# Second attention of a two-layer block: q for two batches in products of 512 columns

## The chip, the core and the metric

The kernel runs on one core of one Trainium2 chip. The metric is the device time of one execution in microseconds (us), the median of several runs. On the core PE is the engine of the matrix products, ACT the scalar engine, DVE the vector engine, POOL the GpSimd engine; SP issues the DMAs.

## What is computed

`x` is 4 batches of 256 rows of 512 numbers, `ctx_4096` 4 batches of 64 rows. Two layers run one after the other, each a cross attention and a feed-forward net; the change is in the second layer's attention. The reference, cut:

```python
def _L1_xattn_ref(hidden_states, cross_attention_states, attention_mask, ...):
    q = (hidden_states @ q_proj_w.T).reshape(B, Q, 32, 128).transpose(0, 2, 1, 3)
    k = (cross_attention_states @ k_proj_w.T).reshape(B, KV, 8, 128).transpose(0, 2, 1, 3)
    v = (cross_attention_states @ v_proj_w.T).reshape(B, KV, 8, 128).transpose(0, 2, 1, 3)
    q = rmsnorm(q, q_norm_w)
    k, v = jnp.repeat(k, 4, axis=1), jnp.repeat(v, 4, axis=1)
    k = rmsnorm(k, k_norm_w)
    scores = jnp.einsum('bhqd,bhkd->bhqk', q, k) * scale + attention_mask
    attn = softmax(scores)
    out = jnp.einsum('bhqk,bhkd->bqhd', attn, v)
    return out.reshape(B, Q, 32 * 128) @ o_proj_w.T
x = x + tanh(g_xattn[0]) * xattn0(layernorm(x), ctx); x = x + tanh(g_ffn[0]) * ffn0(layernorm(x))
x = x + tanh(g_xattn[1]) * xattn1(layernorm(x), ctx); x = x + tanh(g_ffn[1]) * ffn1(layernorm(x))
```

## The kernel before

Everything stays in the core's memory; only weights stream in, through a ring of four `stage` slots of 512 KB (and `kv_stage`). Precision comes from splitting: each operand is a rounded high part (`_hi`, fp32r, written by ACT) and the rest (`_lo`, DVE's or POOL's subtraction), and a product is three passes, hi x hi, hi x lo, lo x hi (`project`, line 512). So each product's result in one of the eight banks of the accumulator is read twice, by ACT for hi and then by DVE for lo, before the bank may be written again.

The order of the work of every engine is written out by hand, one function per engine (`pe_...`, `ac_...`, `ve_...`, `po_...`), and each runs strictly in that order, with semaphores between engines. The second attention has 32 heads in 8 groups of 4 heads that share one k and v head. Its loop runs over passes `jj` (0 to 3), each two groups; a pass has 8 units `i`, a unit being one group and one batch. Three passes run whole (`last` False); of the fourth four units run in the loop, the rest in `pe_tail1` and its fellows, mixed with the start of the feed-forward net. A unit of PE (`pe_unit1`, line 1611) is:

- `pe_p1T`: four transposes of the normalised probabilities `prob1n` of this unit into `t1_bank`;
- `pe_s1(i + 2, 0)` and later `(i + 2, 1)`: scores of the unit after next, two heads each. The moving operand holds k and, beside it, q itself (`kq`), whose diagonal gives the norm of q;
- `pe_vw`, twice: v times the output weights, "value products", into the single bank `w1_bank`; the next one waits for `b_wlo` of the last;
- `pe_q1(i + 3, 0)` and `(i + 3, 1)`: q of two heads each for the unit three ahead, 24 products of 256 columns, into `bank_a` or `bank_b`;
- `pe_o1`, twice: the output products of 128 rows each into the single bank `o1_bank`; each waits until DVE has added the last one into `x_sb` (`ve_add1`, line 1963);
- some units have a job more for the next group, in `t1_bank`: `pe_v1` in units 1 and 5 (12 products of 256), `pe_krow` in unit 2 (24), `pe_kT` in units 4 and 6 (two transposes; the next unit's transposes wait for its low part, `b_klo`).

ACT copies each of these to its high part, makes exp (`ac_exp1`) and the high parts of the weights: `ac_wkv1` in units 0 (wk) and 3 (wv), `ac_wq1` in units 0, 4 (part 0) and 1, 5 (part 1), `ac_wo1` in units 1, 5 (part 0) and 2, 6 (part 1). q takes two copies of ACT, `q1T_hi` and twice its value. POOL (`po_unit1`, line 2141) does, in this order: subtract the maximum from the logits of unit i + 1 (sub); the low part of wk, wv, wq part 1 or wo part 1 where the unit has one; `prob1n` of unit i + 1 (norm); the low part of wq or wo part 0; the q norm of unit i + 2 (rms, a power), its product with the logits, and the mask. DVE (`ve_unit1`, line 1993) begins a unit with the maximum over the logits of unit i + 1, which waits for that mask, then the low part of the transposed probabilities (`p1T_lo`), the scores' diagonal and sum, and so on. For instance:

```python
def pe_p1T(pe, jj, i, last):
    pe.wait_ge(b_norm, nth(jj, i) + 1)
    ...
    if i - 1 in KT_UNITS and not last:
        pe.wait_ge(b_klo, 2 * jj + 3 + KT_UNITS.index(i - 1))
```

Of the kernel before, what the change touches and what calls it, by code (L numbers as in the profile page):

```python
# [60 lines left out]
def flamingo_two_layers(nc, x, ctxT, mask, g_xattn, g_ffn, wq0, wk0, wv0, wo0, wg0T, wu0T, wd0T,  # L61
# [12 lines left out]
    with ctx:  # L74
# [1430 lines left out]
        def pe_q1(pe, jj, i, part):  # L1505

            b = i % BATCH
            if b == 0:
                pe.wait_ge(b_wq_lo, group(jj, i) * 2 + part + 1)
            for hh in range(2):  # L1510
                mm = project(pe, (bank_a, bank_b)[part][:, hh * SEQ:(hh + 1) * SEQ],
                             (lambda k: wq1_hi[:, part, k, hh * HD:(hh + 1) * HD],
                              lambda k: wq1_lo[:, part, k, hh * HD:(hh + 1) * HD]),
                             (lambda k: xT_hi[:, k, b * SEQ:(b + 1) * SEQ], lambda k: xT_lo[:, k, b * SEQ:(b + 1) * SEQ]))
            mm.then_inc(b_q, 1)
# [862 lines left out]
```

## Time and profile before

| | |
|---|---|
| median of 3 runs | 1522.57 us (1521.68 to 1523.81) |
| the profiled execution's own time | 1521.96 us |
| its span, first to last instruction | 1519.9 us |
| PE busy (share of the span) | 1503.8 us (99%) |
| DVE, ACT, POOL busy | 1054.2, 801.3, 516.8 us (69%, 53%, 34%) |
| PE's share of the chain that ended last | 93% |
| granted clock of PE | 1.00 of full speed |

The profile is of one execution. An engine is busy while one of its instructions runs; products of PE overlap, so the time from one's start to the next's start is what a product costs, not its length. The chain that ended last is followed back from the last instruction to what released each step. The rows of the timeline used below have: start (us from the span's start), duration (us), engine, line of the kernel, operation, result <- operands, shapes, count, and in brackets the engine's idle time before it and who ended it.

### The profile page before, as it was taken

The numbers are of one execution on the slowest core, as the hardware profiler recorded it, in microseconds if no ns is written. First come the engines' busy times: TensorE is split into PE (matmuls) and PEld (weight loads), VectorE is DVE, ScalarE is ACT, GpSimd is POOL, SyncE is SP. The second block draws the span as 40 slices with busy tenths as digits, with TensorE's granted clock in tenths as the row PEclk, the third lists the DMA queues.
The fourth block names the chain that finished last, engine by engine and source line by source line (L and its number), as shares of the span: only waits on it lengthen the run. The fifth ranks groups of instructions, "written<-read, shape, count | busy, mean of one in ns | idle before, by whom it ended". The sixth has DMA issues, their size and how long they took to land.

```text
span 1519.9 us, 23310 instructions
## 1 busy us (share of the span) xinstructions
PE 1503.8 (99%) x8624; PEld 1325.0 (87%) x8624; DVE 1054.2 (69%) x2268; ACT 801.3 (53%) x1622; POOL 516.8 (34%) x397
## 2 busy tenths in 40 slices
PE   9999999999999999999999999999999999999999
PEld 8888888888888888888878888899999999987887
DVE  4787778867789677887841515888888788884233
ACT  6554455544455445554533334656656666665443
POOL 4121111211112111111344445767766775640000
PEclk9999999999999999999999999999999999999999
DMA  6000100001000000000133244111111210003332
GB/s 193 25 17 26 42 29 28 15 26 31 29 29 28 15 18 26 28 22 14 30 104 104 83 118 125 43 42 56 56 43 42 70 43 22 18 16 72 73 73 90
DMA packets 102489, 74.63 MB, mean 49 GB/s; under 512 B 33904, under 2 KB 89200, under 8 KB 102384
## 3 DMA queue, kind: packets, MB, share of 16 engines
q1 hardware_dynamic: 102384, 73.23, 16.6%
q8 instruction: 65, 1.06, 0.3%
q14 instruction: 40, 0.33, 0.1%
HBM read 71.12 MB, written 2.10 MB: 48 GB/s over the span
## 4 chain that ended last, share of the span: by engine, by line
PE 93%; DVE 3%; POOL 1%; ACT 1%; issue 1%; DMA 0%; POOLq 0%; DVEq 0%; ACTq 0%
PE bank_a L517 20%; PE bank_s L517 8%; PE bank_b L517 8%; PE bank_s L562 7%; PE bank_t L1586 6%; PE bank_b L626 6%; PE bank_t L626 6%; PE bank_t L1222 5%; PE bank_t L517 4%; PE bank_s L1541 4%; PE bank_t L599 3%; PE bank_t L1575 3%; PE bank_s L613 2%; PE bank_s L611 2%; PE bank_s L610 2%; PE bank_s L599 2%
## 5 line engine op out<-in xcount | busy, mean ns | idle before, releaser
L1112 POOL TENSOR_TENSOR prob<-prob,ones 128x256 f32<-128x256 f32 x64 | 39.3, 614 | 579.8 <-ACT prob L831 579.8
L517 PE MATMUL bank_a<-xT_hi,wq_hi 128*128 128x256 f32 (+1 forms) x504 | 168.9, 335 | 0.3 <-DVE qT_lo L967 0.2
L517 PE MATMUL bank_a<-xT_hi,wq_lo 128*128 128x256 f32 (+1 forms) x504 | 168.9, 335 | 0.0
L517 PE MATMUL bank_a<-xT_lo,wq_hi 128*128 128x256 f32 (+1 forms) x504 | 168.8, 335 | 0.0
L957 DVE TENSOR_REDUCE nmax<-bank_s 128x1 f32<-128x320 f32 x256 | 115.6, 485 | 71.2 <-PE bank_s L562 71.2
L831 ACT ACTIVATE prob<-bank_s,nmax 128x320 f32<-128x320 f32 x256 | 133.9, 535 | 27.2 <-DVE nmax L957 27.2
L886 ACT ACTIVATE oT_hi<-bank_s 128x512 fp32r<-128x512 f32 x62 | 37.1, 598 | 142.9 <-PE bank_s L613 142.9
L517 PEld LDWEIGHTS bank_a<-xT_hi,wq_hi 128*128 128x128 f32 x504 | 95.4, 189 | 12.1 <-issue 0.9
L517 PEld LDWEIGHTS bank_a<-xT_lo,wq_hi 128*128 128x128 f32 x504 | 95.5, 189 | 11.0
L517 PEld LDWEIGHTS bank_a<-xT_hi,wq_lo 128*128 128x128 f32 x504 | 95.5, 189 | 9.7
L985 DVE SCALAR_TENSOR_TENSOR x_sb<-bank_b,gain,x_sb 128x512 f32<-128x512 f32 x128 | 94.9, 741 | 0.4 <-PE bank_b L626 0.3
L985 DVE SCALAR_TENSOR_TENSOR x_sb<-bank_t,gain,x_sb 128x512 f32<-128x512 f32 x128 | 94.9, 741 | 0.0
L1960 DVE TENSOR_TENSOR vw_lo<-bank_t,vw_hi 64x512 fp32r<-64x512 f32 x128 | 87.4, 683 | 2.0
L517 PE MATMUL bank_s<-xT_hi,gu_hi 128*128 128x512 f32 (+1 forms) x224 | 86.2, 386 | 1.9 <-DVE xT_lo L496 1.9
L1317 ACT ACTIVATE h_hi<-h 128x512 fp32r<-128x512 f32 x49 | 31.0, 632 | 105.5 <-DVE h L1367 54.3
L517 PE MATMUL bank_s<-xT_lo,gu_hi 128*128 128x512 f32 (+1 forms) x224 | 86.0, 385 | 0.0
L1000 DVE TENSOR_TENSOR oT_lo<-bank_s,oT_hi 128x512 fp32r<-128x512 f32 x62 | 42.9, 691 | 60.5 <-ACT oT_hi L886 60.5
L1085 POOL TENSOR_TENSOR gu_lo<-stage,gu_hi 128x1024 fp32r<-128x1024 f32 x22 | 52.8, 2398 | 90.2 <-ACT gu_hi L1294 90.2
L1745 ACT ACTIVATE vw_hi<-bank_t 64x512 fp32r<-64x512 f32 x128 | 75.7, 591 | 13.4 <-PE bank_t L1575 11.3
L992 DVE TENSOR_TENSOR pT_lo<-bank_t,pT_hi 128x512 fp32r<-128x512 f32 x124 | 80.0, 685 | 1.9
L1085 POOL TENSOR_TENSOR wq_lo<-stage,wq_hi 128x1024 fp32r<-128x1024 f32 x32 | 76.9, 2405 | 12.5 <-ACT wq_hi L807 12.3
L882 ACT ACTIVATE pT_hi<-bank_s 128x512 fp32r<-128x512 f32 x62 | 37.1, 598 | 83.1 <-PE bank_s L599 83.1
(339 smaller groups left out, 4876.8 us busy)
## 6 DMA issues: line engine op xcount, KB each, us to landing
stage<-in_wq SPq DMA_DIRECT2D x16, 512.0 KB, 3.9
stage<-in_wo SPq DMA_DIRECT2D x16, 512.0 KB, 3.4
stage<-in_wq1T SPq DMA_DIRECT2D x16, 512.0 KB, 3.6
stage<-in_wo1T SPq DMA_DIRECT2D x16, 512.0 KB, 3.6
stage<-in_wg0T SPq DMA_DIRECT2D x22, 256.0 KB, 3.0
stage<-in_wu0T SPq DMA_DIRECT2D x22, 256.0 KB, 3.4
stage<-in_wd0T SPq DMA_DIRECT2D x22, 256.0 KB, 3.5
stage<-in_wg1T SPq DMA_DIRECT2D x28, 128.0 KB, 2.4
```

The source lines that it names most:

```text
L517: mm = pe.matmul(out_ap, a(c), b(c), start=first and c == chunks[0] and n == 0, stop=last and c == chunks[-1] and n == len(passes) - 1)
L562: mm = pe.matmul(bank_s[j % 2][:, 0:KVL0], q[:, s, q0:q0 + P], kk[:, b, :], start=n == 0, stop=n == 2)
L599: mm = pe.transpose(pT_bank_of(i, step, last)[:, j * P:(j + 1) * P], pT_chunk(i, j, c), ident[:, :])
L626: mm = pe.matmul(wo_bank[c][:, :], o[:, q0:q0 + P], w[:, par, hh, :], start=n == 0, stop=n == 2)
L831: ac.activation(prob[:, i % 2, j, 0:KVL0], bank_s[j % 2][:, 0:KVL0], ACT.Exp, bias=nmax[:, j:j + 1], accum_out=rsum[:, i % 2, j:j + 1]).th ...
L957: ve.tensor_reduce(nmax[:, j:j + 1], bank_s[j % 2][:, 0:KVL0], AX_X, ALU.max, negate=True).then_inc(a_max, 1)
L985: ve.scalar_tensor_tensor(out=x_sb[:, t, :], in0=wo_bank[c][:, :], scalar=gain[:, i % 2, j:j + 1], in1=x_sb[:, t, :], op0=ALU.mult, op1=AL ...
L992: ve.tensor_tensor(pT_lo[:, c, :], bank[:, :], f32(pT_hi[:, c, :]), ALU.subtract).then_inc(a_tlo, 1)
L1085: po.tensor_tensor(dst, src, f32(hi), ALU.subtract).then_inc(done, 1)
L1222: mm = pe.matmul(ffn_acc[n][q][:, :], t[h][:, par, q * P:(q + 1) * P], t[w][:, par, :], start=f == 0 and k == 0, stop=f == nf - 1 and k == ...
L1586: mm = pe.matmul(o1_bank[:, :], p[:, hp, c * P:(c + 1) * P], w[:, i // 2 % 2, i % 2, hp, :], start=hp == 0 and k == 0, stop=hp == 1 and k ...
L1960: ve.tensor_tensor(vw_lo[rows, a, b, c, :], w1_bank[rows, :], f32(vw_hi[rows, a, b, c, :]), ALU.subtract).then_inc(b_wlo, 1)
```

## The change

q of the second attention is made for two batches at once. A job `(p, h)` is head `h` of pair `p` (two units of neighbouring batches, 16 pairs in all): 12 products of 512 columns into `bank_a` (even heads) or `bank_b` (odd heads). It waits until the job two before has left its bank (`b_qlo`). Jobs are numbered one after the other (`job`), and scores wait for the job of their second head. In the loop an odd unit has jobs 0, 1 and 2 of a pair, an even unit job 3, which the second scores of that unit need. In the even units ACT does exp and the job's two copies right after the first scores, ahead of the weights' high parts and of the value product; DVE does the sum of exp (`ve_rec1`) and the job's low part ahead of the value product's. Ahead of the loop stand seven jobs (six pieces before); in the tail one job (two pieces before). q's buffers are twice as wide; to make room, `ad_row`, `tgad` and `ln_out` lie over buffers of the second attention, wk1 is placed so that `ln_out` covers it, and the odd units' transposed probabilities of the tail lie in wv1. The diff, cut; the functions of DVE change as those of ACT do.

```diff
@@ buffers
-        VW, Q1, L1, K1 = 8 * DM, GH1 * SEQ, TB * GH1 * CTX, 2 * BATCH * 2 * CTX
+        VW, Q1, L1, K1 = 8 * DM, GH1 * 2 * SEQ, TB * GH1 * CTX, 2 * BATCH * 2 * CTX
-        q1T_lo = sb(r1, "q1T_lo", [P, GH1, SEQ], F32R)
+        q1T_lo = sb(r1, "q1T_lo", [P, GH1, 2 * SEQ], F32R)
...
+        sb(r2, "behind_rows", [P, 2 * VW + K1 + 3 * Q1 + 4 * L1 + WQ1 + WO1 + WKV1 + V1 + KR])
+        ad_row = sb(r2, "ad_row", [P, DM])
+        tgad = sb(r2, "tgad", [P, DM])
+        ln_out = sb(r2, "ln_out", [P, 4, DM])
@@ pe_q1
+        def job(p, h):
+            return GH1 * p + h + 1
+
+        def pe_q1(pe, p, h):
+            g, part, hh, n = p // 2, h // 2, h % 2, job(p, h)
+            pe.wait_ge(b_wq_lo, g * 2 + part + 1)
+            if n > 2:
+                pe.wait_ge(b_qlo, n - 2)
+            cols = slice(p % 2 * 2 * SEQ, (p % 2 + 1) * 2 * SEQ)
+            project(pe, (bank_a, bank_b)[hh][:, :],
+                    (lambda k: wq1_hi[:, part, k, hh * HD:(hh + 1) * HD],
+                     lambda k: wq1_lo[:, part, k, hh * HD:(hh + 1) * HD]),
+                    (lambda k: xT_hi[:, k, cols], lambda k: xT_lo[:, k, cols])).then_inc(b_q, 1)
@@ pe_s1
-            pe.wait_ge(b_qlo, n + 1)
-            pe.wait_ge(b_q2, n + 1)
+            done = job(nth(jj, i) // 2, 2 * part + 1)
+            pe.wait_ge(b_qlo, done)
+            pe.wait_ge(b_q2, done)
@@ pe_unit1
+            ahead2, odd, p = not (last and i + 2 >= UNITS1), i % 2, (nth(jj, i) + 3) // 2
             pe_p1T(pe, jj, i, last)
             if ahead2:
                 pe_s1(pe, jj, i + 2, 0)
+            if not odd:
+                pe_q1(pe, p, 3)
+            if ahead2:
                 pe_vw(pe, jj, i // 2 + 1, i % 2 * 2)
-            if ahead3:
-                pe_q1(pe, jj, i + 3, 0)
+            if odd:
+                pe_q1(pe, p, 0)
             pe_o1(pe, jj, i, 0)
...
             pe_o1(pe, jj, i, 1)
-            if ahead3:
-                pe_q1(pe, jj, i + 3, 1)
+            if odd:
+                pe_q1(pe, p, 1)
+                pe_q1(pe, p, 2)
@@ pe_tail1
             pe_s1(pe, jj, 6, 0)
+            pe_q1(pe, 4 * jj + 3, 3)
             pe_vw(pe, jj, 3, 0)
-            pe_q1(pe, jj, 7, 0)
...
             pe_o1(pe, jj, 4, 1)
-            pe_q1(pe, jj, 7, 1)
@@ ac_unit1
             if ahead2:
                 ac_cross(ac, jj, i + 2, 0)
+            if not odd:
+                ac_exp1(ac, jj, i + 1)
+                ac_q1(ac, p, 3)
             if i == WK_UNIT and not last:
...
             if ahead2:
                 ac_vw(ac, jj, i // 2 + 1, i % 2 * 2)
-            if not (last and i + 1 >= UNITS1):
-                ac_exp1(ac, jj, i + 1)
-            if ahead3:
-                ac_q1(ac, jj, i + 3, 0)
+            if odd:
+                if not (last and i + 1 >= UNITS1):
+                    ac_exp1(ac, jj, i + 1)
+                ac_q1(ac, p, 0)
```

How this moves the instructions, at two places. ACT in unit 0 of a pass, from the copy of the first scores to that of the second (`wk_hi` and `wq_hi` are weights' high parts, `kq<-bank` and `kq<-kq` the two copies of q, `prob<-logit` the exp). Before:

```order
L1759 ACTIVATE logit<-bank_s 128x2x128 [waits b_scores,b_exp]
L807 ACTIVATE wk_hi<-kv_stage 128x1024 [waits kv_stage_loaded,b_krow]
L1745 ACTIVATE vw_hi<-bank_t 64x512 [waits b_vw]
L1745 ACTIVATE vw_hi<-bank_t 64x512
L1765 ACTIVATE prob<-logit 128x512 [waits b_norm,b_sub]
L1721 ACTIVATE kq<-bank_a 128x512 [waits b_q]
L1725 ACTIVATE kq<-kq 128x512 [waits b_q_hi]
L807 ACTIVATE wq_hi<-stage 128x1024 [waits b_q,stage_loaded0]
L1759 ACTIVATE logit<-bank_s 128x2x128 [waits b_scores]
```

After:

```order
L1766 ACTIVATE logit<-bank_s 128x2x128 [waits b_scores,b_exp]
L1772 ACTIVATE prob<-logit 128x512 [waits b_norm,b_sub]
L1735 ACTIVATE kq<-bank_b 128x512 [waits b_q]
L1737 ACTIVATE kq<-kq 128x512 [waits b_q_hi]
L812 ACTIVATE wk_hi<-kv_stage 128x1024 [waits kv_stage_loaded,b_krow]
L1752 ACTIVATE vw_hi<-bank_t 64x512 [waits b_vw]
L1752 ACTIVATE vw_hi<-bank_t 64x512
L812 ACTIVATE wq_hi<-stage 128x1024 [waits b_q,stage_loaded0]
L1766 ACTIVATE logit<-bank_s 128x2x128 [waits b_scores]
```

Exp and q's copies moved from behind `vw_hi` to ahead of `wk_hi` and `vw_hi`.

PE from the last output product of unit 4 to the next unit's transposes. Before, the last three of 24 q products stand between (`bank_b<-xT,wq`):

```order
L517 MATMUL bank_b<-xT_hi,wq_hi 128x256
L517 MATMUL bank_b<-xT_lo,wq_hi 128x256
L517 MATMUL bank_b<-xT_hi,wq_lo 128x256
L1559 MATMUL bank_t<-ident,prob1n 128x128 [waits b_k_lo,b_norm]
L1559 MATMUL bank_t<-ident,prob1n 128x128 x3
```

After:

```order
L1618 MATMUL bank_t<-ident,k_row 128x128 [waits b_k_normed]
L1618 MATMUL bank_t<-ident,k_row 128x128
L1596 MATMUL bank_t<-vw_hi,p1T_hi 128x512 [waits b_acc]
L1596 MATMUL bank_t<-vw_lo,p1T_hi 128x512
L1596 MATMUL bank_t<-vw_hi,p1T_lo 128x512
L1596 MATMUL bank_t<-vw_hi,p1T_hi 128x512
L1596 MATMUL bank_t<-vw_lo,p1T_hi 128x512
L1596 MATMUL bank_t<-vw_hi,p1T_lo 128x512
L1569 MATMUL bank_t<-ident,prob1n 128x128 [waits b_k_lo,b_norm]
L1569 MATMUL bank_t<-ident,prob1n 128x128 x3
```

The transposes that wait for kT's low part now follow the output product directly; no q product is left behind it in an even unit.

## Rows read from the trace of the kernel before

**Rows 1.** The page: busy time, share of the span and instructions of each engine.
```profile
PE 1503.8 (99%) x8624; PEld 1325.0 (87%) x8624; DVE 1054.2 (69%) x2268; ACT 801.3 (53%) x1622; POOL 516.8 (34%) x397
```

**Rows 2.** Busy times by stage: one pass of the second attention's loop.
```profile
core 0: us, PE busy (x) PEld busy (x) DVE busy (x) ACT busy (x) POOL busy (x), PEclk, DMA share, GB/s
...
1174.00:1278.00 104.00, 104.00 (x741) 97.76 (x740) 87.38 (x257) 64.80 (x114) 73.44 (x52) 1.00 0.16 47
```

**Rows 3.** Timeline of PE, unit 0 of the third pass: start, duration, work.
```profile
1174.28 0.60 PE L1559 MATMUL bank_t<-ident,prob1n 128*128 128x128 f32 x4
1174.64 0.36 PE L1541 MATMUL bank_s<-kq 128*128 128x256 f32 x1
...
1175.68 0.40 PE L1575 MATMUL bank_t<-wo_hi,v_hi 128*128 128x512 f32 x1
...
1176.38 0.28 PE L517 MATMUL bank_a<-xT_hi,wq_hi 128*128 128x256 f32 x1
...
1179.24 0.40 PE L1586 MATMUL bank_t<-vw_hi,p1T_hi 128*128 128x512 f32 x1
...
1180.63 0.28 PE L1541 MATMUL bank_s<-kq 128*128 128x256 f32 x1
...
1181.58 0.40 PE L1575 MATMUL bank_t<-wo_hi,v_hi 128*128 128x512 f32 x1
...
1182.28 0.40 PE L1586 MATMUL bank_t<-vw_hi,p1T_hi 128*128 128x512 f32 x1
...
1186.53 0.60 PE L1559 MATMUL bank_t<-ident,prob1n 128*128 128x128 f32 x4
```

**Rows 4.** Timeline of PE in the first attention: a stretch of six q products.
```profile
504.06 0.39 PE L517 MATMUL bank_a<-xT_hi,wq_hi 128*128 128x512 f32 x1
...
505.42 0.39 PE L606 MATMUL bank_s<-pT_hi,v_hi 128*128 128x512 f32 x1
```

**Rows 5.** Timeline of ACT, the same unit.
```profile
1174.48 0.60 ACT L1721 ACTIVATE kq<-bank_b 128x512 fp32r<-128x512 f32 x1 [3.04 <-PE bank_b L517]
1175.12 0.63 ACT L1725 ACTIVATE kq<-kq 128x512 fp32r<-128x512 f32 x1
...
1176.39 1.06 ACT L807 ACTIVATE wk_hi<-kv_stage 128x1024 fp32r<-128x1024 f32 x1
1177.34 1.20 ACT L1745 ACTIVATE vw_hi<-bank_t 64x512 fp32r<-64x512 f32 x2
1178.57 0.63 ACT L1765 ACTIVATE prob<-logit 128x512 f32<-128x512 f32 x1
```

**Rows 6.** Timeline of DVE, the same unit and the next one's first wait.
```profile
1176.32 0.68 DVE L1925 TENSOR_TENSOR p1T_lo<-bank_t,p1T_hi 128x512 fp32r<-128x512 f32 x1
...
1178.20 1.40 DVE L1960 TENSOR_TENSOR vw_lo<-bank_t,vw_hi 64x512 fp32r<-64x512 f32 x2
...
1181.19 0.74 DVE L1966 SCALAR_TENSOR_TENSOR x_sb<-bank_t,tg,x_sb 128x512 f32<-128x512 f32 x1
...
1188.42 0.69 DVE L1947 TENSOR_REDUCE mx<-logit 128x8 f32<-128x512 f32 x1 [0.37 <-POOL logit L2118]
```

**Rows 7.** Timeline of DVE in unit 4: kT's low part.
```profile
1238.79 0.48 DVE L1988 SCALAR_TENSOR_TENSOR kq<-bank_t,kscale,kq 128x256 fp32r<-128x256 f32 x1
```

**Rows 8.** Timeline of POOL, unit 0.
```profile
1176.48 1.05 POOL L2122 TENSOR_TENSOR logit<-logit,mx 128x512 f32<-128x512 f32 x1 [0.84 <-DVE mx L1947]
1177.54 2.41 POOL L1085 TENSOR_TENSOR wk_lo<-kv_stage,wk_hi 128x1024 fp32r<-128x1024 f32 x1
1180.63 1.05 POOL L2128 TENSOR_TENSOR prob1n<-prob,rinv 128x512 f32<-128x512 f32 x1 [0.68 <-DVE rinv L1954]
1181.73 2.40 POOL L1085 TENSOR_TENSOR wq_lo<-stage,wq_hi 128x1024 fp32r<-128x1024 f32 x1
...
1187.09 1.29 POOL L2118 TENSOR_TENSOR logit<-logit,mask_sb 128x512 f32<-128x512 f32 x1
```

**Rows 9.** Timeline of PE: the start of the fourth pass.
```profile
1278.42 0.60 PE L1559 MATMUL bank_t<-ident,prob1n 128*128 128x128 f32 x4
```

**Rows 10.** Waits of PE: total, times, longest.
```profile
PE bank_a L751 <- POOL ident L2214: 1.7, 1, 1.7
```

More of the change, by code:

```diff
@@ L101, in flamingo_two_layers @@
         au_sb = sb(ctx, "au_sb", [P, NF0])
-        ad_row = sb(ctx, "ad_row", [P, DM])
-        tgad = sb(ctx, "tgad", [P, DM])
         r0 = ExitStack()
@@ L1503, in group @@
             return 2 * jj + i // BATCH
[L1505 to L1515, printed above, removed]
+        def job(p, h):
[10 more added lines that the diff above has]
+                    (lambda k: xT_hi[:, k, cols], lambda k: xT_lo[:, k, cols])).then_inc(b_q, 1)
         def kq_moving(i, h, c, twice):
             k_at = (i // BATCH % 2 * BATCH + i % BATCH) * 2 * CTX
-            q_at = K1 + twice * Q1 + h * SEQ + c * P
+            q_at = K1 + twice * Q1 + h * 2 * SEQ + i % 2 * SEQ + c * P
             base = kq[:, k_at:k_at + P]
@@ L1801, in ac_wq1 @@
             if n:
-                ac.wait_ge(b_q, 16 * jj + 8 * (n - 1) + 6 + part + 1)
+                ac.wait_ge(b_q, job(2 * (2 * jj + n) - 1, 2 * part + 1))
             split_hi(ac, wq1_hi[:, part], slot(k).rearrange("p (c n) -> p c n", c=KC), b_wq_hi)
@@ L1812, in ac_unit1 @@
         def ac_unit1(ac, jj, i, last):
-            ahead2, ahead3 = not (last and i + 2 >= UNITS1), not (last and i + 3 >= UNITS1)
+            ahead2, odd, p = not (last and i + 2 >= UNITS1), i % 2, (nth(jj, i) + 3) // 2
             more, n = not (last and i >= BATCH), i // BATCH + 1
@@ L1849, in ac_unit1 @@
                 ac_v1(ac, 2 * jj + 2, t1_bank)
-            if ahead3:
-                ac_q1(ac, jj, i + 3, 1)
+            if odd:
+                ac_q1(ac, p, 1)
+                ac_q1(ac, p, 2)
         def ac_tail1(ac, jj):
@@ L1993, in ve_unit1 @@
         def ve_unit1(ve, jj, i, last):
-            ahead2, ahead3 = not (last and i + 2 >= UNITS1), not (last and i + 3 >= UNITS1)
+            ahead2, odd, p = not (last and i + 2 >= UNITS1), i % 2, (nth(jj, i) + 3) // 2
             if not (last and i + 1 >= UNITS1):
@@ L1999, in ve_unit1 @@
                 ve_s1(ve, jj, i + 2, 0)
+            if not odd:
+                ve_rec1(ve, jj, i + 1)
+                ve_q1(ve, p, 3)
+            if ahead2:
                 ve_vw(ve, jj, i // 2 + 1, i % 2 * 2)
-            if not (last and i + 1 >= UNITS1):
-                ve_rec1(ve, jj, i + 1)
-            if ahead3:
-                ve_q1(ve, jj, i + 3, 0)
+            if odd:
+                if not (last and i + 1 >= UNITS1):
+                    ve_rec1(ve, jj, i + 1)
+                ve_q1(ve, p, 0)
             ve_add1(ve, jj, i, 0)
@@ L2020, in ve_unit1 @@
             ve_add1(ve, jj, i, 1)
-            if ahead3:
-                ve_q1(ve, jj, i + 3, 1)
+            if odd:
+                ve_q1(ve, p, 1)
+                ve_q1(ve, p, 2)
         def ve_tail1(ve, jj):
```

110 lines of the change are left out of this document (52 added, 58 removed).

## The prediction

> **What bounds the kernel now.** I read the page's busy times first, then the busy times by stage, then the timeline of one unit of the second attention, engine by engine. [rows 1]: PE is busy for 99% of the span, with DVE at 69% and ACT at 53%, so PE's stream of products sets the time. [rows 2] is one whole pass of the second attention's loop (eight units): PE 104.00 of 104.00 us, DVE 87.38, POOL 73.44, granted clock 1.00. The reader should see two things there: nothing makes PE wait today, and DVE and POOL have only 16% and 29% of slack, as an average over units. [rows 3] is unit 0 of that pass on PE. It starts at 1174.28 and the next at 1186.53, and every piece follows the last without a gap. Its two pieces of q (24 products each, 2.86 us) lie between the short pieces. They are the time in which ACT, DVE and POOL finish what the next piece needs.
>
> **What goes: cheaper products.** Before, q costs 64 pieces of 24 products of 256 columns. One piece runs from 1176.38 to 1179.24, 2.86 us or 0.119 us a product [rows 3]. Afterwards there are 64 jobs of 12 products of 512 columns. The same kind of product in the first attention takes (505.42 - 504.06) / 6 = 0.227 us [rows 4], so a job is 2.72 us. Gain on PE: 64 x (2.86 - 2.72) = 9.0 us, of which 28 units of the loop hold 7.8 and the start and tail the rest. ACT and DVE do as many 128x512 evacuations as before; the three edits of memory (rows of layernorm, ad_row and tgad laid over attention buffers, odd units' transposed probabilities in wv1 instead of wk1) move no instruction and add no wait in the order of the engines, so I cost them at nothing; nothing has to hide them.
> The Trainium skill ("TensorE: Matmul & The Clock Gate", section on the back-to-back issue gap) gives a warm gap of N / 2.4 + 2.5 ns. By that, an estimate, 1536 gaps of 109 ns against 768 of 216 ns would save only 1.9 us. The trace has both widths, so the measured 9.0 stands in my sum; either way the gain is small.
>
> **What moves: the cover.** Units now alternate. An odd unit has three jobs (one before its first output product, two at its end); an even unit has one, ahead of its first value product, and ends without any. I walk through them with the durations of today's rows, t = 0 at an even unit's transposes; at that point two jobs (5.4 us) have just run and all engines have caught up. From [rows 3] on PE: transposes 0.36, first scores 1.04, value product (vw) 0.70, output product (o1) 1.39, second scores 0.95.
> *Even unit, PE without waits:* scores to 1.40, job to 4.12, vw to 4.82, o1 to 6.21, scores to 7.16, second vw to 7.86, second o1 to 9.25, next unit. Two units are 2 x 12.24 = 24.5 us before and 23.9 now.
> *First wait: one bank for vw.* The second vw needs vw_lo of the first. ACT starts 0.20 after PE's end (1174.48 against 1174.28) and needs 1.27 for a job's two copies [rows 5]: 4.32 to 5.59. Before, vw came ahead of the job and its copies too; now they stand behind. vw_hi (1.20 for both halves) runs 5.6 to 6.8, vw_lo on DVE (0.70 behind the last half, [rows 6]) to 7.55, then the addition into x_sb (0.74) to 8.3, and the second o1 waits for that: 8.35 instead of 7.86, **0.5 us**. In units 0, 2 and 6 ACT also makes a weight's high part (1.06, [rows 5]) between the job's copies and vw_hi. Then the addition ends at 9.35 and o1 starts at 9.4: **1.54 us**.
> *Second wait: kT.* In units 4 and 6 the bank of kT is the one of the next transposes. DVE does k_lo after the second scores (1.4) and vw_lo (1.4): at 11.5 in unit 4 and 12.5 in unit 6 (its own 0.48 is in [rows 7]), where PE is done at 10.0 and 11.1. Today a piece of q stands between. **About 1.5 us** each, six times.
> *Third wait: POOL.* In unit 0 POOL has sub, wk_lo, norm, wq_lo, rms, rms product and mask, from 1176.48 to 1188.38 [rows 8]. Already now DVE's maximum of unit 1 waits 0.37 for that mask (1188.42, [rows 6]). After the change wk_hi comes at 5.6 to 6.7 instead of 2.1 to 3.2, because exp and the job stand ahead of it, and norm and all the rest queue behind wk_lo on POOL. From norm's start to the mask's end is 1188.38 - 1180.63 = 7.75, so wk_lo 6.7 to 9.1, mask done at 16.9. Unit 1 has started at 10.8, its maximum waits until 16.9, behind it on DVE p1T_lo, which PE's o1 needs at 15.6 and gets at 18.2: **2.6 us**. From the start of p1T_lo to the end of the addition DVE takes 1181.93 - 1176.32 = 5.6 [rows 6], so the second o1 starts at 23.15, and with two jobs the pair ends at 30.0.
> *The pairs*, each against 24.5 plus its extras today, V1 12 products (1.43), krow 24 (2.87), kT two transposes (0.26):
> Units 0 and 1: 30.0 against 25.9, +4.1.
> Units 2 and 3: first wait 1.54, then krow, unit 3 starts at 13.7; POOL's power for k waits for krow's squares (14.5), mask at 16.85, addition at 23.05, end 29.95 against 27.35, +2.6.
> Units 4 and 5: starts of unit 5 at 11.55, mask at 14.55, addition at 20.8, end 27.7 against 26.2, +1.5.
> Units 6 and 7: unit 7 starts at 12.55, mask at 15.0, addition at 21.25, end 28.1 against 24.7, +3.4.
> One pass is +11.6, so 104.1 us (1174.28 to 1278.42, [rows 9]) becomes 115.7. Three passes: +34.9. The last half pass has no wk, krow or kT: by the same walk +1.8 and +3.6. Loop: **+40.3**, the gain of its cheaper products already in it.
> *Start and tail:* ahead of the loop stand seven jobs for six pieces, 19.04 - 17.16 = +1.9, and the last two batches' layernorm must be done before head 0 of the second pair; between 0 and +5 in all, I take +2. The tail loses two pieces and gets one job, -3.0 at best; but o1 then waits for DVE's additions there, nothing at worst. I take -0.4, nearest to DVE's queue of 5.6 per unit.
> **Sum:** 40.3 + 2.0 - 0.4 = +42 on the profiled execution's 1521.96 (0.6 below the median of the three runs): 1564.
>
> **Rivals.** *A, PE stays full (0.05, faster).* Everything depends on vw_lo being ready at 7.16 of an even unit; if ACT took vw_hi before the job's copies, or the average slack of [rows 2] counted, no wait would be left and only the gain would show: 1522 - 9 = 1513. For it: the averages, DVE 87.4 of 104. Against: ACT's order in the change, and one bank. It decides at one point: ACT must be through by 6.5 and is through at 6.8, or 7.9.
> *B, only the first two waits are real (0.18).* If POOL's mask comes in time, because its spans are rough or wk_hi starts earlier, the waits are 10 x 1.54 + 4 x 0.5 + 6 x 1.5 = 26.4, less 7.8, plus 2: +20, 1543. For it: POOL's average. Against: the 0.37 that its mask costs already, with 3.5 us less delay.
> *C, the clock falls (0.04).* PE would have a wait of 1.5 to 2.7 us in almost every unit. So far its longest single wait is 1.7 [rows 10], with the granted clock at 1.00 in every stretch. Were the clock at its lower level (1.2 GHz instead of 2.4) for a tenth of the loop's 370 us, that part would take twice as long: +37 more, 1601. The Trainium skill's "TensorE: Matmul & The Clock Gate" (HAM oscillation) tells of kernels whose waits between bursts of products bring the slow clock back again and again; by that rule this is what would happen here.
> *D, the products don't get cheaper (0.02).* If 12 products of 512 columns took as long as 24 of 256, 9 us go: 1573.
> *E, waits and gain cancel (0.03):* within 0.2% of before.
> My forecast has 0.68.
>
> **How the numbers follow.** 1564 is the sum of the likeliest case. The range takes in B at its lower end (1543, less a few for PE latency) and at the upper one start and tail at +5 and 0 and D: 1564 + 3 + 0.4 + some 6 for handovers between engines that I set at nearly nothing: 1574. A and C stay out, as does most of E. A difference of 0.2% (3 us) is about what a measurement of this kernel can tell from none. Faster is A with a margin, 0.05; same is E, 0.03; slower all the rest, 0.92.
>
> **What would show it.** In the changed profile a q product should follow the last after 0.227 us. The loop's pass should last 115.7 us with PE idle in each unit: idle ahead of the value products or the output products (released by DVE's vw_lo or x_sb), ahead of the transposes of prob1n after kT (released by k_lo), and in unit 1 ahead of its first o1, with DVE's maximum idle until POOL's mask for some 4 us. PE's share should fall from 99% to about 96%; DVE's and ACT's busy times stay. A pass of 104 us or less, or waits only of the first two kinds, would refute me.

## The result, and the profile after

The changed kernel takes 1568.61 us (median of four runs, 1566.79 to 1568.76) against 1522.28 for the kernel before, run on the same chip: a ratio of 1.0299, 95% interval 1.0286 to 1.0311, so 3% slower. The profiled span is 1564.8 us, 44.9 more than before. The forecast was 1564, range 1540 to 1574. The profiled execution itself took 1566.79 us, against 1521.96 before.

The page's busy times, and the busy times by stage for one pass (1201 to 1317 us), of the changed kernel:

```profile
PE 1507.3 (96%) x7856; PEld 1284.0 (82%) x7856; DVE 1059.4 (68%) x2268; ACT 804.5 (51%) x1622; POOL 515.7 (33%) x397
```

```profile
1201.00:1317.00 116.00, 104.55 (x549) 87.23 (x548) 88.91 (x257) 65.74 (x114) 73.24 (x51) 1.00 0.14 42
```

Read them against [rows 1] and [rows 2]. PE has 768 instructions fewer and falls to 96% busy. The pass is 12 us longer, yet the busy times of DVE, ACT and POOL are nearly what they were, and the clock is at its full level: the work did not get slower, PE waits. The waits of PE, sorted by total (us, times, longest), say for what:

```profile
PE bank_t L1585 <- DVE vw_lo L1967: 18.5, 19, 1.4
PE bank_t L1569 <- DVE kq L1995: 10.9, 6, 2.1
PE bank_t L1596 <- DVE x_sb L1973: 8.6, 8, 1.5
PE bank_t L1596 <- DVE p1T_lo L1932: 2.5, 5, 0.5
PE bank_t L482 <- DVE ln_out L476: 2.2, 1, 2.2
```

Before, the longest wait of all was 1.7 us [rows 10]. Now the value products wait for DVE's `vw_lo`, the transposes behind kT for `k_lo` (tile `kq`, longest 2.1), the output products for `x_sb`.

PE, units 0 and 1 of the third pass (unit 0 is in [rows 3]). The brackets hold the idle time and who ended it:

```profile
1201.37 0.60 PE L1569 MATMUL bank_t<-ident,prob1n 128*128 128x128 f32 x4
...
1202.76 0.39 PE L522 MATMUL bank_b<-xT_hi,wq_hi 128*128 128x512 f32 x1
...
1205.50 0.39 PE L1585 MATMUL bank_t<-wo_hi,v_hi 128*128 128x512 f32 x1
...
1209.88 0.50 PE L1585 MATMUL bank_t<-wo_hi,v_hi 128*128 128x512 f32 x1 [1.23 <-DVE vw_lo L1967]
...
1212.16 0.60 PE L1569 MATMUL bank_t<-ident,prob1n 128*128 128x128 f32 x4
...
1215.12 0.50 PE L1585 MATMUL bank_t<-wo_hi,v_hi 128*128 128x512 f32 x1 [1.42 <-DVE vw_lo L1967]
...
1219.34 0.50 PE L1596 MATMUL bank_t<-vw_hi,p1T_hi 128*128 128x512 f32 x1 [0.53 <-DVE p1T_lo L1932]
...
1231.23 0.60 PE L1569 MATMUL bank_t<-ident,prob1n 128*128 128x128 f32 x4
```

12 q products of 512 columns last 1205.50 - 1202.76 = 2.74 us, 0.228 each. The gain is there and small. Unit 0 takes 10.79 us, unit 1 19.07; with two equal shares of q and no waits unit 0 would be near 12, and unit 1, which has v's products too, near 13.4. The second value product, wanted at about 1208.5, starts at 1209.88. ACT shows why:

```profile
1206.33 0.63 ACT L1737 ACTIVATE kq<-kq 128x512 fp32r<-128x512 f32 x1
1206.87 1.04 ACT L812 ACTIVATE wk_hi<-kv_stage 128x1024 fp32r<-128x1024 f32 x1
1207.82 1.19 ACT L1752 ACTIVATE vw_hi<-bank_t 64x512 fp32r<-64x512 f32 x2
```

`vw_hi` stands third, behind the job's copies and `wk_hi`, 6.4 us after the start of the unit where it was 3.1 in [rows 5]. POOL, in the same stretch, and DVE:

```profile
1207.99 2.38 POOL L1090 TENSOR_TENSOR wk_lo<-kv_stage,wk_hi 128x1024 fp32r<-128x1024 f32 x1 [3.38 <-ACT wk_hi L812]
1210.33 1.05 POOL L2140 TENSOR_TENSOR prob1n<-prob,rinv 128x512 f32<-128x512 f32 x1
1211.33 2.40 POOL L1090 TENSOR_TENSOR wq_lo<-stage,wq_hi 128x1024 fp32r<-128x1024 f32 x1
...
1216.68 1.29 POOL L2130 TENSOR_TENSOR logit<-logit,mask_sb 128x512 f32<-128x512 f32 x1
```

```profile
1211.83 1.93 DVE L1949 TENSOR_SCALAR q_var<-q_ss 128x8 f32<-128x8 f32 x1
1213.67 1.40 DVE L1967 TENSOR_TENSOR vw_lo<-bank_t,vw_hi 64x512 fp32r<-64x512 f32 x2
...
1218.00 0.69 DVE L1954 TENSOR_REDUCE mx<-logit 128x8 f32<-128x512 f32 x1 [2.15 <-POOL logit L2130]
1218.61 0.68 DVE L1932 TENSOR_TENSOR p1T_lo<-bank_t,p1T_hi 128x512 fp32r<-128x512 f32 x1
```

POOL idles 3.38 us for `wk_hi`, then runs without a pause up to the mask, which ends at 1217.97, 16.6 after the unit pair began (forecast 16.9). DVE's maximum waits for it, and `p1T_lo` starts at +17.2 (forecast 17.5). So the third wait of the prediction is there: POOL's late mask holds the output product of unit 1. What was not expected is the first of the four rows on DVE: `q_var`, 8 numbers a row, takes 1.93 us, and ends as POOL's `wq_lo` ends (1213.73). It holds `vw_lo` behind it, so PE loses 1.42 us ahead of the value product of unit 1 (the row at 1215.12) and only 0.53 ahead of its first output product, o1 (1219.34).

The difference of the spans, from the starts of PE's transposes. The rows of two units are of the third pass:

| stretch | before | after | difference | forecast |
|---|---|---|---|---|
| up to the loop | 964.73 | 968.79 | +4.1 | +2 |
| units 0, 1 | 25.9 | 29.86 | +4.0 | +4.1 |
| units 2, 3 | 27.35 | 29.99 | +2.6 | +2.6 |
| units 4, 5 | 26.2 | 28.37 | +2.2 | +1.5 |
| units 6, 7 | 24.7 | 28.06 | +3.4 | +3.4 |
| loop of 28 units | 364.09 | 404.67 | +40.6 | +40.3 |
| tail | 191.1 | 191.3 | +0.2 | -0.4 |

A pass grew from 104.1 to 116.3 us, by 12.2 where the forecast had 11.6. The first pass grew by 10.9 alone: in the kernel before, its first pair took 27.2 us (964.73 to 991.92) and not 25.9, with this wait in it, which no later pass has:

```profile
PE bank_t L1586 <- DVE x_sb L1966: 1.0, 1, 1.0
```

### The profile page after: what moved, and what is told of

It reads as the page before. It is cut to its first block, busy times and chain, and to the rows that moved or that the text cites. A ratio compares the mean times of both kernels' runs of the same rounds, so it can differ in the third digit from the quotient of the medians.

```text
span 1564.8 us, 21835 instructions
## 1 busy us (share of the span) xinstructions
PE 1507.3 (96%) x7856; PEld 1284.0 (82%) x7856; DVE 1059.4 (68%) x2268; ACT 804.5 (51%) x1622; POOL 515.7 (33%) x397
## 4 chain that ended last, share of the span: by engine, by line
PE 80%; DVE 8%; POOL 6%; issue 3%; ACT 2%; DMA 0%; POOLq 0%; DVEq 0%; ACTq 0%
PE bank_a L522 18%; PE bank_s L522 8%; PE bank_s L567 7%; PE bank_b L522 6%; PE bank_b L631 6%; PE bank_t L631 6%; PE bank_t L1227 4%; PE bank_t L522 4%; PE bank_t L604 3%; PE bank_t L1596 3%; PE bank_s L615 2%; PE bank_s L616 2%; PE bank_s L618 2%; PE bank_s L604 2%; DVE vw_lo L1967 1%
## 5 line engine op out<-in xcount | busy, mean ns | idle before, releaser
L522 PE MATMUL bank_a<-xT_hi,wq_hi 128*128 128x512 f32 x376 | 146.6, 390 | 0.2 <-DVE qT_lo L972 0.2
L522 PE MATMUL bank_a<-xT_hi,wq_lo 128*128 128x512 f32 x376 | 146.5, 390 | 0.0
L522 PE MATMUL bank_a<-xT_lo,wq_hi 128*128 128x512 f32 x376 | 146.4, 389 | 0.0
L1967 DVE TENSOR_TENSOR vw_lo<-bank_t,vw_hi 64x512 fp32r<-64x512 f32 x128 | 87.7, 685 | 18.6 <-ACT vw_hi L1752 16.6
L1090 POOL TENSOR_TENSOR wo_lo<-stage,wo_hi 128x1024 fp32r<-128x1024 f32 x32 | 76.7, 2399 | 25.8 <-ACT wo_hi L812 25.8
L522 PEld LDWEIGHTS bank_a<-xT_hi,wq_hi 128*128 128x128 f32 x376 | 70.6, 188 | 15.9 <-issue 0.8
L522 PEld LDWEIGHTS bank_a<-xT_hi,wq_lo 128*128 128x128 f32 x376 | 70.6, 188 | 14.9
L522 PEld LDWEIGHTS bank_a<-xT_lo,wq_hi 128*128 128x128 f32 x376 | 70.6, 188 | 14.9
```

Of the source, the lines that this page charges most:

```text
L522: mm = pe.matmul(out_ap, a(c), b(c), start=first and c == chunks[0] and n == 0, stop=last and c == chunks[-1] and n == len(passes) - 1)
L1090: po.tensor_tensor(dst, src, f32(hi), ALU.subtract).then_inc(done, 1)
L1967: ve.tensor_tensor(vw_lo[rows, a, b, c, :], w1_bank[rows, :], f32(vw_hi[rows, a, b, c, :]), ALU.subtract).then_inc(b_wlo, 1)
```

## The experiments

The theory: the loss comes from the uneven share of q between units, by three handovers (order on ACT, kT, POOL's mask). Its nearest rival prices the same waits one by one, as if they added up. By the medians the loss is 46 us (1568.6 - 1522.3), by the profiled executions 44.9. The ratios below are to the kernel before on the same chip.

**1. ACT's order alone.** In even units the weights' high parts (`wk_hi` in unit 0, `wo_hi` in units 2 and 6) go ahead of exp and of the job's two copies again. `vw_hi` stays behind these copies.

```diff
@@ ac_unit1
-            if not odd:
-                ac_exp1(ac, jj, i + 1)
-                ac_q1(ac, p, 3)
             if i == WK_UNIT and not last:
...
                 ac_wo1(ac, jj, n, 1)
+            if not odd:
+                ac_exp1(ac, jj, i + 1)
+                ac_q1(ac, p, 3)
             if ahead2:
                 ac_vw(ac, jj, i // 2 + 1, i % 2 * 2)
```

> The changed kernel, with one move on ACT alone: in even units the weights' high parts (wk, wo) are made again ahead of exp and of q's two copies; PE and DVE as in the change. My theory (handovers set by each engine's order; the length of a pass follows from a walk through the queues) expects: the first wait of every even unit falls to 0.5 us, POOL's mask of units 0, 2 and 6 comes 2 to 3 us earlier, a pass is 111.6 us (units 0 and 1 27.5, 2 and 3 28.7, 4 and 5 28.4 as before, 6 and 7 27.0) instead of 116.3, the whole 1553. Rival (the even unit is simply too short for DVE's work, whatever the order): no difference, within 2 us of 1568.6.

1556.11 us, ratio 1.0218 (1.0201 to 1.0235), 3 us above the 1553 expected; a fall of the granted clock in the loop, told below, has 1.6 of them. PE's waits for `vw_lo`, and POOL's `wk_lo` and mask in unit 0 of the third pass, which starts at 1194.83 here:

```profile
PE bank_t L1585 <- DVE vw_lo L1967: 5.6, 19, 0.6
```

```profile
1198.07 2.41 POOL L1090 TENSOR_TENSOR wk_lo<-kv_stage,wk_hi 128x1024 fp32r<-128x1024 f32 x1
...
1208.03 1.29 POOL L2130 TENSOR_TENSOR logit<-logit,mask_sb 128x512 f32<-128x512 f32 x1
```

18.5 us became 5.6 and units 0 and 1 took 27.75 instead of 29.86. The place of the weights' high parts costs 12.5 us of the 46 (1568.6 - 1556.1). This is not the first wait alone. The mask ends 14.5 us after the pair's start instead of 16.6, so it comes earlier by the 2.1 us that the pair gained: the edit takes away the larger part of the first wait and brings the third one forward, and the run doesn't part the two. The waits for `kq` (10.9) and `x_sb` (8.6) are as they were. What `vw_hi`'s own place behind the copies costs, this run doesn't show, as it did not move.

**2. kT earlier.** In units 4 and 6 kT moves from the end of the unit to just behind the first output product, ahead of the second scores, on PE, ACT and DVE.

```diff
@@ pe_unit1, ac_unit1 and ve_unit1 alike
+            if i in KT_UNITS and not last:
+                pe_kT(pe, jj + 1, KT_UNITS.index(i), t1_bank)
...
-                if i in KT_UNITS:
-                    pe_kT(pe, jj + 1, KT_UNITS.index(i), t1_bank)
```

> The changed kernel, with kT right behind the first output product on PE, ACT and DVE, so that its low part is ready before the next unit's transposes. If the second wait is additive, as my rival B priced it, about 10.9 us go (1558). By the walk it is not: unit 5 and unit 7 start 1.6 us earlier but their output products still wait for POOL's mask and DVE's queue behind it, so units 4 and 5 give back at most 0.7 us in each pass and 6 and 7 nothing: 1566 to 1568.6.

1566.96 us, ratio 1.0288 (1.0271 to 1.0305), within the 1566 to 1568.6 of the walk; the additive reading had 1558.

```profile
PE bank_t L1596 <- DVE x_sb L1973: 11.1, 8, 1.5
PE bank_t L1596 <- DVE p1T_lo L1932: 5.4, 11, 0.5
```

The wait for `kq` is gone from the list, 10.9 us of it, and the kernel is only 1.6 us quicker: unit 5 starts 2.4 us earlier, but its mask does not come earlier (14.5 us after the pair's start in both kernels), so PE waits for `p1T_lo` and `x_sb` instead. The second wait is shown not to be additive here; rival B's sum is wrong in this term.

**3. The value product ahead of the job, on every engine.** PE, ACT and DVE of even units get the order they had before the change; the shares stay one and three.

```diff
@@ pe_unit1 (ac_unit1, ve_unit1 alike)
-            if not odd:
-                pe_q1(pe, p, 3)
             if ahead2:
                 pe_vw(pe, jj, i // 2 + 1, i % 2 * 2)
-            if odd:
-                pe_q1(pe, p, 0)
+            pe_q1(pe, p, 0 if odd else 3)
```

> The changed kernel, with the even units in the order of before on PE, ACT and DVE: value product ahead of the one job of q, weights' high parts ahead of it; still three jobs in odd units and one in even ones. The order theory expects the first wait gone, DVE's q_var seldom late, a pass of about 109 us (27.0, 28.4, 27.2, 26.3), the whole 1543. The rival (too little PE work in even units for DVE and POOL, whatever the order) expects the pass to stay at 116 us. What is left over the 101.9 us of PE's own work is then the price of the uneven split itself.

1557.83 us, ratio 1.0228 (1.0211 to 1.0245): both expectations failed, the theory's 1543 (a pass of 109 us) and the rival's 116 us a pass.

```profile
PE bank_s L1551 <- DVE q1T_lo L1920: 11.5, 15, 0.8
```

A new wait took the place of the old one. The second scores want the job's low part, which DVE makes after the sum of exp, some 0.7 us too late. My walk through the unit had overlooked this. It also shows what the early place of the job in the change is for, and that 34 to 36 us are lost with either order while the shares stay uneven (experiments 1 and 3): here 113.2 us a pass, of which PE's own work is 104.1 - 8 x 0.28 = 101.9.

**4. The form of `q_var`.** The `tensor_scalar` becomes a `scalar_tensor_tensor` with a second operand in memory.

```diff
@@ ve_unit1, logits
-                ve.tensor_scalar(q_var[:, :], q_ss..., 1.0 / HD, EPS, ALU.mult,
-                                 ALU.add).then_inc(b_var, 1)
+                ve.scalar_tensor_tensor(out=q_var[:, :], in0=q_ss..., scalar=1.0 / HD,
+                                        in1=eps[:, 0:1].broadcast_to([P, TB * GH1]), op0=ALU.mult,
+                                        op1=ALU.add).then_inc(b_var, 1)
```

> The changed kernel, with DVE's small q_var (128x8, tensor_scalar, in the trace 0.16 us mostly but up to 1.92 where POOL's long subtraction runs, ending together with it) as a scalar_tensor_tensor with a third operand from memory. If the long ones come from an access that such a tensor_scalar shares with POOL and the other form doesn't use, all 32 take under 0.3 us and units 4 and 5 lose 0.7 us each pass: 1566.5. If the other form shares it too, the long ones stay and the time stays at 1568.6.

1567.36 us, ratio 1.0299 (1.0282 to 1.0316), nothing. The group of this instruction (min/median/max in ns):

```profile
L1949 DVE SCALAR_TENSOR_TENSOR q_var<-q_ss,eps x32: 151/156/1926, 954.7 to 1393.9; 128x8 f32<-128x8 f32 x32
```

The long ones stay, so this form is held as the other is; what `q_var`'s stretch costs the kernel is not measured by this run.

**5. and 6. Two jobs in each unit.** Both jobs of a unit in a row ahead of the first output product, value products ahead of the jobs on every engine, six jobs ahead of the loop and two in the tail; in 6 kT is moved as in experiment 2 as well.

```diff
@@ pe_unit1 (ac_unit1, ve_unit1 alike)
-            if odd:
-                pe_q1(pe, p, 0)
+            pe_q1(pe, p, 0 if odd else 2)
+            pe_q1(pe, p, 1 if odd else 3)
...
-            if odd:
-                pe_q1(pe, p, 1)
-                pe_q1(pe, p, 2)
```

> The changed kernel with two jobs of q in every unit (heads 0 and 1 of a pair in odd units, 2 and 3 in even ones), back to back between the first value product and the first output product; same products, same memory. If the loss is the uneven split (cover missing in even units), the loop is again PE's own work, 101.9 us a pass instead of 116.3, but for kT: its low part is ready at 13.9 of a unit whose PE work ends at 12.2, 1.6 us twice a pass. Pass 105 to 106, the whole 1524 to 1528. If wide products or the wide buffers were slow in themselves, it would stay above 1550.

> As the last one, and kT right behind the first output product. Here, with nothing else late behind it, kT's wait should be additive, unlike in the uneven order: 3.2 us a pass, 9 to 10 in all; pass 102 to 103, the whole 1514 to 1518, below before by the saving of 512 columns. If POOL's mask is late at the start of the next units (walk: 3.9 to 4.3 us into the unit, and PE feels it from 4.4 on), 1 to 2 us a pass more: 1520.

1553.69 us (ratio 1.0204, 1.019 to 1.0218) and 1543.54 us (1.0135, 1.0119 to 1.015). Both missed by 20 us and more (expected 1524 to 1528, and 1514 to 1520), but their difference, 10.2 us, is the kT wait, which is paid in full here. Even shares alone are not enough. The tail is 3.2 us longer in both (194.6 against 191.3). In experiment 6, DVE and then POOL in the stretch from one maximum to the next:

```profile
1162.78 0.69 DVE L1942 TENSOR_REDUCE mx<-logit 128x8 f32<-128x512 f32 x1 [1.62 <-POOL logit L2111]
...
1167.65 0.69 DVE L1916 TENSOR_TENSOR q1T_lo<-bank_a,kq 128x512 fp32r<-128x512 f32 x1
1169.05 0.69 DVE L1916 TENSOR_TENSOR q1T_lo<-bank_b,kq 128x512 fp32r<-128x512 f32 x1 [0.71 <-ACT kq L1730]
...
1172.79 0.16 DVE L1937 TENSOR_SCALAR q_var<-q_ss 128x8 f32<-128x8 f32 x1
...
1177.20 0.69 DVE L1942 TENSOR_REDUCE mx<-logit 128x8 f32<-128x512 f32 x1 [2.16 <-POOL logit L2111]
```

```profile
1173.03 1.65 POOL L2097 TENSOR_TENSOR q_rms<-q_var,neg_half 128x8 f32<-128x8 f32 x1 [4.29 <-DVE q_var L1937]
1174.75 1.04 POOL L2105 TENSOR_TENSOR logit<-logit,q_rms 128x512 f32<-128x512 f32 x1
1175.88 1.29 POOL L2111 TENSOR_TENSOR logit<-logit,mask_sb 128x512 f32<-128x512 f32 x1
```

Follow the ring: the maximum at 1162.78 lets DVE go on to `p1T_lo`, the first scores, `vw_lo`, the sum and the two low parts of q (the second waits for PE's job and its copy on ACT as well); those release the second scores, their diagonal and `q_var` (1172.79); that releases POOL, which had idled 4.29 us, and POOL's mask (1177.17) releases the next maximum at 1177.20. One turn is 14.4 us here (13.6 in the mean of a pass, 108.7 us for eight units), PE's own work of a unit 12.7 in the mean (101.9 / 8). Every engine idles in turn, and none is the bound by its busy share (PE 98%, DVE 68%). With both jobs in a row ahead of the scores, the second low part lies on that ring. A second cost is not of this ring: with no job at a unit's end, the transposes behind v's products wait for DVE's `v_lo`, 8.1 us in 7 waits:

```profile
PE bank_s L1551 <- DVE q1T_lo L1916: 10.1, 9, 1.3
PE bank_t L1569 <- DVE v_lo L1979: 8.1, 7, 1.2
```

**7. The memory edits alone.** The kernel before, with the rows laid over attention buffers, the wide q buffers (half used), wk1 moved and the tail's probabilities in wv1.

```diff
@@ buffers
+        sb(r2, "behind_rows", [P, 2 * VW + K1 + 3 * Q1 + 4 * L1 + WQ1 + WO1 + WKV1 + V1 + KR])
+        ad_row = sb(r2, "ad_row", [P, DM])
...
+        ln_out = sb(r2, "ln_out", [P, 4, DM])
```

> The kernel before with the edits of memory alone: q's buffers twice as wide (half used), layernorm's rows, ad_row and tgad laid over attention buffers, wk1 moved, the tail's odd probabilities in wv1. My prediction costed them at nothing: within 0.1% of before. A rival (operands at other places in memory collide with other engines' accesses, or a queue moves): a difference of 2 us or more.

1522.38 us, ratio 1.0 (0.9991 to 1.0009). They cost nothing, as forecast.

**8. Even spread with the parts apart.** Each unit has one job ahead of its first output product and one at its end; the two copies of a job on ACT are parted (both high parts first), and the weight of the first job is split one unit earlier.

```diff
@@ pe_unit1
-            if not odd:
-                pe_q1(pe, p, 3)
...
-            if odd:
-                pe_q1(pe, p, 0)
+            pe_q1(pe, p, 1 if odd else 3)
...
-            if odd:
-                pe_q1(pe, p, 1)
-                pe_q1(pe, p, 2)
+            pe_q1(pe, p if odd else p + 1, 2 if odd else 0)
@@ ac_unit1 (ve_unit1 in the same order)
+            if odd:
+                ac_q1_hi(ac, p, 0)
...
-            if i % BATCH == 0 and more:
-                ac_wq1(ac, jj, n, 0)
+            if i % BATCH == 3 and not last:
+                ac_wq1(ac, jj, n + 1, 0)
```

> The changed kernel with two jobs a unit at the places of before (one behind the first value product, one at the unit's end): the pair's first job stands at the end of an even unit and stays in its bank until the next unit's first scores have read the old head; value products ahead of q in all units; wq part 0 made one unit earlier. Theory (what counts is the time between a job and its first reader, and that no job's low part lies on the ring scores - q_var - POOL - mask - maximum - scores): a pass of 102 to 103 us, the whole 1517 to 1521, at or just below before. Rival (any pairing of batches must lose, since four jobs must fit between two scores): a pass of 108 us or more as in the last two, 1540.

1528.79 us, ratio 1.0037 (1.0023 to 1.0051). Of the 46 us some 40 are back. The theory had expected more, 1517 to 1521, at or below the kernel before. The run changes shares, places, ACT's order and the weight's time together; what each of them gives is not measured. What was left on PE:

```profile
PE bank_s L1551 <- DVE q1T_lo L1930: 5.8, 8, 1.1
PE bank_t L1596 <- DVE x_sb L1975: 2.5, 5, 1.5
```

**9. and 10. The mask's price.** POOL's addition of the mask is left out, in the changed kernel and, as a control, in the one before. Both leave out the attention mask and nothing else; the semaphore is still raised in its place.

```diff
@@ po_unit1
-            m = mask_sb[:, :, :]...
-            l4 = logit[:, i % 2]...
-            po.tensor_tensor(l4, l4, m, ALU.add).then_inc(b_mask, 1)
+            po.sem_inc(b_mask, 1)
```

> The changed kernel without the mask's addition on POOL (1.3 us a unit; this part of the computation is left out). My theory says POOL's chain sets units 0 and 1, 2 and 3, 6 and 7, and PE with kT's wait units 4 and 5: they shorten by 1.3, 1.3, 0.8 and 0: 3.4 a pass, 12.8 in all, 1556. If POOL is only followed, not followed by, the time stays at 1568.6.

> The kernel before without the mask's addition (left out as in the last one), the control: POOL's chain has slack there, so nothing changes: 1521 to 1523.

1553.09 us (ratio 1.0202, 1.0186 to 1.0217) and 1520.89 us (0.9989, 0.9979 to 0.9998). The same 1.29 us instruction is worth 15.5 us in the changed kernel (12.8 were expected) and about 2 in the one before, 1.3 of them in its first pair, whose wait for `x_sb` is gone. In the changed kernel it saves, by pairs of a pass, 1.3, 1.7, 0 and 0.8 us: units 4 and 5, whose first wait is that for kT, gain nothing. So POOL's path to the mask is on the critical path in three pairs of four, which is the third wait.

**11. The scores later.** Experiment 8, with the second value product ahead of the second scores in even units, on PE alone.

```diff
@@ pe_unit1
-                pe_s1(pe, jj, i + 2, 1)
+                if odd:
+                    pe_s1(pe, jj, i + 2, 1)
                 pe_vw(pe, jj, i // 2 + 1, i % 2 * 2 + 1)
+                if not odd:
+                    pe_s1(pe, jj, i + 2, 1)
```

> The even spread of the job's parts (as in e8), with one more edit: in even units PE alone issues the second value product ahead of the second scores, so that the low part of q on DVE has some 0.7 us more. In e8 PE waited for that low part 5.8 us in 8 long waits and more in short ones, about 0.65 us in each of some 14 even units. Theory (the ring of handovers was short by that wait alone): the wait goes, 14 x 0.65 = 9 us, so about 1520 us, within 0.3% of the kernel before. Rival: second scores 0.7 us later put the sum's diagonal, q's variance and the mask of the even unit later by as much, so that the wait only moves to the first output product: nothing or a small loss, 1529 us or more.

1526.23 us, ratio 1.0026 (1.0016 to 1.0036), 2.6 us less than experiment 8 by its median instead of 9. The waits and one pass:

```profile
PE bank_t L1596 <- DVE x_sb L1978: 6.0, 9, 1.5
...
PE bank_s L1551 <- DVE q1T_lo L1933: 0.8, 1, 0.8
```

```profile
1070.00:1174.00 104.00, 102.61 (x549) 87.14 (x548) 87.39 (x256) 63.17 (x114) 73.28 (x52) 1.00 0.17 52
```

The wait for the low part is gone (5.8 to 0.8) and that for `x_sb` has grown (2.5 to 6.0), by 3.5 us: mostly the rival. But the pass is now 104.2 us, as long as before the change, with PE idle for 1.4 of it, and the loop takes 363.8 us against 364.1. So the whole +40.6 of the loop comes from the jobs' shares, places and orders, and none of it from products of 512 columns or from the memory. The products' gain of 7.8 us is still lost, for the larger part in short waits.

**12. The start.** Experiment 11, with DVE's last layernorm moved ahead of a low part and of the first unit's logits.

```diff
@@ DVE, ahead of the loop
+            ve_ln_norm(ve, 2, 3)
...
-            ve_ln_norm(ve, 2, 3)
```

> e11, and at the start of the second attention DVE's last layernorm is put ahead of two operations that PE wants later. Theory (the start of the changed kernel is 4.06 us late because PE waits 2.2 us for that layernorm and the granted clock then falls to 0.66 over 5 us): the wait falls to about 0.8 us, the stretch behind it is granted 1.00, and 2 to 3 us are saved against e11, about 1517 us. Rival: the chain of the first unit (sum, mask) comes later by the same time, the wait only moves into unit 0, and the time is that of e11 within 1 us; if the clock still falls with the shorter wait, the wait was not what brought it down.

1526.8 us, ratio 1.003 (1.0019 to 1.0041): the rival, no gain. The wait for DVE's `ln_out` (2.2 us) is gone from the list, but PE's wait for ACT's `ln_out` went from 1.6 to 3.2 us, and the clock falls all the same. Of the changed kernel first (a stretch on PE and the busy times), then of this one:

```profile
955.71 1.94 PE L482 MATMUL bank_t<-ident,ln_out 128*128 128x128 f32 x8 [2.20 <-DVE ln_out L476]
...
958.93 0.39 PE L1585 MATMUL bank_t<-wo_hi,v_hi 128*128 128x512 f32 x1
```

```profile
955.00:960.00 5.00, 4.29 (x21) 4.15 (x22) 4.11 (x9) 1.75 (x4) 4.20 (x3) 0.66 0.02 3
```

```profile
955.00:960.00 5.00, 3.67 (x18) 3.24 (x18) 4.91 (x16) 2.38 (x4) 1.77 (x2) 0.69 0.01 3
```

The start was 4.4 us late in 11, so experiment 11, the best version with products of 512 columns, has its loop at the time of before and its start still in debt. It is 4 us slower than the kernel before, and no version beat it.

## Why the prediction was right, and where it was not

The forecast, 1564 with slower at 0.92, came out at 1568.6, inside the range, and the case it named (POOL's mask late, on top of the first two waits) is the one that happened. Between profiled executions the sum was +42 and the difference 44.9, of which the start has 2.1 and the tail 0.6. By its steps:

- **Cheaper products, 9.0 us.** Right in size: 12 in 2.72 to 2.74 us. The trace shows 0.227 us a product at 512 columns against 0.119 at 256, so rival D is out. The back-to-back gap of the Trainium skill ("TensorE: Matmul & The Clock Gate") would have given 1.9 in all, by the prediction's estimate; the trace differs, and the trace decides.
- **First wait, vw.** Right in mechanism and in size: unit 0 took 10.79 us, as 9.25 + 1.54 had said. Experiment 1 takes away the part that a weight's high part had in it, and 12 us go, but the mask comes earlier by the same edit.
- **Second wait, kT.** There, six times, 1.8 us in the mean and 2.1 at the longest instead of about 1.5. Its place in the sum was right, since the walk let the next unit's start absorb it (experiment 2: only 1.6 us).
- **Third wait, the mask.** Forecast at +16.9, measured +16.6; experiments 9 and 10 show 15.5 us against 2. But the 2.6 us of PE's wait was told at the wrong place: only 0.5 stood ahead of o1. The step that missed is DVE's queue: it took `q_var` for a short instruction, and it was held 1.93 us, so `vw_lo` and PE's value product were late by 1.4 us first, and the rest came at o1. The pair's total is unchanged (29.86 against 30.0), because the mask sets its end either way.
- **The pairs.** Three of four to within 0.15 us. Units 4 and 5 were under-sized by 0.7: `k_lo` came at +12.1 instead of +11.5, in that unit behind a `q_var` of 0.76 us. That the loop's sum fits so well (+40.6 against +40.3) is in part luck: two passes lost 0.6 us more than forecast, and the first lost 0.7 less, because the kernel before had a slow first pair that the sum did not know of.
- **Start, +2.** Mis-sized: +4.06, the largest miss of the sum. The parts read from the trace are 1.9 for one job more, 1.2 for a longer wait for the last layernorm (2.20 against 0.97), and 1.1 for the clock: eight transposes and eight scores took 958.93 - 955.71 = 3.2 us, and at full clock, from 949.73 on, the same pieces took about 2.1. Against them stands a wait of 0.5 us at 960.11 in the kernel before, which is gone. These make 3.7; the rest, 0.4, I can't place.
- **Tail, -0.4.** +0.2. No gain was left there; that the output products' wait for DVE took it is argued and not shown by a run.
- **Rival B** fell by experiments 9 and 2: the third wait is real, and the waits don't add up. **Rival C**, the slow clock in the loop, did not come: the three passes of 116 us were granted 1.00, with waits of up to 2.1 us in them. In experiment 1 it came once in the loop, behind a wait for kT of 2.12 us (0.91 from 1264 to 1282 us, 1.6 us on one pair of units). The waits that the Trainium skill ("TensorE: Matmul & The Clock Gate", section on HAM oscillation) tells of are longer ones, for DMAs. What bears on this loop is its section on a second HAM failure mode, short idle stretches between groups of products that bring the slow clock again and again; the trace does not agree, with its 1.00 in all three passes.
- Memory edits at nothing: right (experiment 7).

What stays open: what `q_var`'s stretch costs by itself, since the other form tried was not free of it; how the 40 us of experiment 8 divide among its edits; what brings the clock down at the start, where 1.33 us of waiting behind one of 0.59 was enough in experiment 12, though longer waits left it alone in the loop; and whether the last 1.4 us a pass of experiment 11 can be had.

## What to carry to other kernels

Where one engine is at 99% and the others at 70% or less, the filler pieces between handovers are part of the schedule: moving 2.7 us of products from one unit to the next lost some 48 us in waits in the loop, against the 8 us that the cheaper products gained. Before such a move, walk the ring of handovers (here maximum, low parts, scores, variance, mask, maximum) and compare one turn with the unit's length; a busy share tells nothing of it. And a wait that is taken away is worth its length only if the next unit isn't waiting for something else that did not move: of the kT wait of some 10 us, 1.6 came back in one kernel and all of it in another.

## What the hardware showed that was not expected

DVE's `q_var`, 128x8, takes 0.16 us as a rule and up to 1.93, there until POOL's running subtraction of a weight ends (1213.73 in the rows above). In the changed kernel 14 of its 32 executions took more than 0.3 us, and each of them ended 0.02 to 0.03 us after such a subtraction. In the kernel before there were 14 as well, and the longest took 0.93. Written with two operands in memory it goes up to 1.926 just the same. The Trainium skill ("SBUF — State Buffer", section on who interferes with whom) says that such DVE instructions and GpSimd ones that read memory lock each other out of a shared pair of ports for a whole instruction, and it names both forms, that with a single tensor in a two-port mode and that with two inputs in memory; by that rule, the trace agrees. DVE instructions that have one operand in the accumulator kept their usual times beside POOL: two of `vw_lo` took 1.41 us from 1208.42 on, inside POOL's `wk_lo`, and 1.40 from 1213.67 on, where POOL's subtraction was over.

PE's granted clock fell to its lower level, 1.2 GHz, for a part of the start, after waits of 0.59 and 2.20 us (0.66 as the mean of 955 to 960). In the same place of the kernel before, after waits of 0.62 and 0.97 us, it stayed at 2.4.
